# Two transfers of the first layer's up weights asked for later in the queue

**Profile.** How to read it: one execution, slowest core, us unless ns; L and a number is a source line. 1 busy time by engine, 2 the same in 40 slices (tenths; PEclk the granted TensorE clock), 3 DMA queues, 4 the chain that set the end, 5 groups by cost and what they waited for, 6 DMA issues and landing times.

```text
span 102.7 us, 1935 instructions; the slowest of 8 cores (99.9 to 102.7 us)
## 1 busy us (share of the span) xinstructions
PE 92.0 (90%) x618; PEld 61.5 (60%) x624; DVE 71.6 (70%) x252; ACT 63.4 (62%) x140; POOL 26.8 (26%) x56
## 2 busy tenths in 40 slices
PE   5979999948986999999999999999996999788991
PEld 2244574423542649325847488877795887378990
DVE  5288797949688596699984637868789641887531
ACT  4146339470397659976989797863488429595400
POOL 7349979808672004000000720420000000000000
PEclk9999999999999999999999999999999999999999
DMA  2899999999930000000000000000000000000001
GB/s 65 162 277 239 286 273 308 353 361 261 280 141 2 0 0 6 3 0 0 0 0 0 0 0 10 0 0 0 0 0 0 6 0 0 0 0 0 6 0 51
DMA packets 3433, 7.94 MB, mean 77 GB/s; under 512 B 544, under 2 KB 1472, under 8 KB 3296
## 3 DMA queue, kind: packets, MB, share of 16 engines
q1 hardware_dynamic: 3424, 7.82, 26.4%
HBM read 7.69 MB, written 0.13 MB: 76 GB/s over the span
## 4 chain that ended last, share of the span: by engine, by line
PE 55%; DMA 12%; ACT 9%; SPq 9%; DVE 8%; issue 5%; DVEq 0%; ACTq 0%
DMA W<-in_w 12%; PE bank L1021 10%; PE bank L1004 5%; PE bank L1093 4%; ACT L567 4%; PE bank L885 4%; PE bank L810 3%; PE bank L920 3%; PE bank L1066 2%; SPq L434 2%; SPq L438 2%; PE bank L896 2%; PE bank L909 2%; PE bank L814 2%; PE bank L946 2%
## 5 line engine op out<-in xcount | busy, mean ns | idle before, releaser
L1218 DVE TENSOR_REDUCE mx<-bank 128x16 f32<-128x512 f32 x18 | 12.0, 687 | 4.5 <-PE bank L814 3.4
L567 ACT ACT_TABLE_LOAD x9 | 11.5, 1283 | 0.2
L1021 PE MATMUL bank<-wdn,MID 128*128 128x256 f32 (+1 forms) x48 | 11.5, 382 | 0.1
L1021 PEld LDWEIGHTS bank<-wdn,MID 128*128 128x128 f32 (+1 forms) x48 | 8.8, 190 | 2.2 <-issue 0.8
L496 POOL TENSOR_SCALAR XN<-X,less_mean,rstd 128x128 f32<-128x128 f32 x18 | 8.9, 508 | 1.9 <-ACT rstd L580 1.7
L383 POOL TENSOR_SCALAR PX<-P 128x512 f32<-128x512 f32 x4 | 2.6, 658 | 24.9 <-DVE P L1286 22.9
L613 ACT ACTIVATE PT<-bank 128x512 f32<-128x512 f32 x16 | 8.3, 597 | 0.1
L1038 PE MATMUL bank<-idle 128*128 128x512 bf16 x21 | 7.1, 489 | 1.1 <-POOL idle L499 1.1
L810 PE MATMUL bank<-KR,QR 128*128 128x512 f32 x16 | 7.7, 511 | 0.1
L635 ACT ACTIVATE MID<-bank,bup 128x256 f32<-128x256 f32 (+1 forms) x12 | 5.2, 470 | 3.8 <-PE bank L1004 3.7
L1195 DVE BATCH_NORM_STATS2 stats<-bank 128x6 f32<-128x128 f32 x20 | 4.9, 290 | 3.6 <-PE bank L920 3.4
(11 more groups left out here) (193 smaller groups left out, 207.7 us busy)
## 6 DMA issues: line engine op xcount, KB each, us to landing
XBT<-in_x_t SPq DMA_DIRECT2D x4, 256.0 KB, 10.3
wdn<-in_w_down SPq DMA_DIRECT2D x1, 1024.0 KB, 15.3
W<-in_w SPq DMA_DIRECT2D x1, 848.0 KB, 12.0
X<-in_x SPq DMA_DIRECT2D x3, 256.0 KB, 7.5
wup<-in_w_up SPq DMA_DIRECT2D x1, 682.0 KB, 9.0
wdn<-in_w_dn SPq DMA_DIRECT2D x1, 576.0 KB, 16.8
wup<-in_w_up SPq DMA_DIRECT2D x1, 576.0 KB, 17.7
wdn<-in_w_tail SPq DMA_DIRECT2D x1, 384.0 KB, 16.3
```

Source lines behind the costliest of these rows:

```text
L567: act.preload_act_table_set(name)
L1021: ins = pe.matmul(bank[k][:, 2 * D * (g % 2):2 * D * (g % 2) + 2 * D], MID[0:rows_in, NF * g + f, 128 * j:128 * j + 128], wdn[0:rows_in, f ...
L1218: dve.tensor_reduce(mx[:, at, :], bank[k][:].rearrange("p (h k) -> p h k", h=H), AX_X, ALU.max)\
```

**Starting point.**

| what | value |
|---|---|
| time, median of 3 runs | 104.94 us (104.06 to 106.07) |
| the profiled execution's own time | 104.49 us |
| its slowest core (core 4): span | 102.7 us |
| span of cores 0 to 7 | 100.3, 101.4, 100.8, 101.7, 102.7, 99.9, 101.3, 101.2 us |
| busy on core 4 | TensorE 90%, VectorE 70%, ScalarE 62%, GpSimd 26% |
| granted TensorE clock | 1.0 of full speed on all cores |
| TensorE idle ahead of line 737 for a part of W | core 4: 1.4 us; core 0: 0.4 us; other cores: no TensorE wait listed there |
| issue to landing | wup (line 454) 9.0 us; last part of W 12.0 us |

**Task.**

```python
# x [4, 512, 128], ctx_1024 [4, 32, 128], 16 heads of 8
x = x + tanh(g_xattn[0]) * attention0(layernorm(x), ctx_1024, mask_if1)
# 8 experts choose 256 tokens each; W_up [4, 128, 341] is shared by pairs of experts
x = x + tanh(g_ffn[0]) * expert_ffn0(layernorm(x))     # silu(tokens @ W_up + b_up) @ W_down + b_down
x = x + tanh(g_xattn[1]) * attention1(ctx_1024, layernorm(x), mask_ik0)
# router of 16 experts, top 4, and 2 shared ones
x = x + tanh(g_ffn[1]) * expert_ffn1(layernorm(x))
```

**Change tried.** The load of wup (682 KB) and that of its bias bup (6 KB) move from ahead of the fifth part of W, two batches of raw rows, the last rows of x and the second mask to behind the last part of W. No transfer changes in size or form, and no other engine's list changes.

```diff
             rows(3)
-            sp.dma_start(wup[:].rearrange("p g f -> p (g f)"), w_up).then_inc(up_in, 16)
-            sp.dma_start(bup[:], b_up).then_inc(bup_in, 16)
             weights_part(CHOICE)
             raw_rows(1)
             rows(4)
             raw_rows(2)
             sp.dma_start(mask1[64:96, :], mask_t1).then_inc(mask_in[2], 16)
             weights_part(LAYER1)
+            sp.dma_start(wup[:].rearrange("p g f -> p (g f)"), w_up).then_inc(up_in, 16)
+            sp.dma_start(bup[:], b_up).then_inc(bup_in, 16)
             raw_rows(3)
```

**Effect.** Faster: a run takes 1.1% less time than it did.

| | time, median | ratio to the kernel before, 95% interval |
|---|---|---|
| before | 104.72 us (104.06 to 106.07, 4 runs) | |
| changed | 103.34 us (103.14 to 103.47, 4 runs) | 0.9886 (0.9846 to 0.9925) |
| changed, measured once more in a later sitting | 103.75 us (102.98 to 104.72, 10 runs), before 104.48 us | 0.9909 (0.9868 to 0.995) |

The kernel is faster by 0.9 to 1.1%, about 1 us. The ratios leave out executions whose time lay well above the others, in most of which a core's clock fell (the longest, 109.3 us, was one of the ten of the kernel that waits on bup); the medians don't. Where cores are averaged over executions, these are the ones that the ratio uses.

The account below looks back on a forecast made before the run. The prediction took the chain of waits through the last part of W, ahead of layer two's keys, to bound the slowest core. From about 1.2 us, capped near 1.0, it took 0.6: 104.94 - 0.6 = 104.3 us, range 103.3 to 105.2 us.

Parts of the forecast that it names:

- The place: Keys of layer two (line 737) on TensorE: wait 1.36 us for the last part of W, on the chain of waits.
- The transfer: Load queue: taking 682 KB of wup from ahead of W's last part frees about 2 to 2.4 us; the wait vanishes.
- No new wait: wup lands near 22.5 us, first read at 33.60 us; GpSimd's 3.16 us wait at line 528 ends at the same moment.
- the way to slower: Raw rows of batch 3 held back, GpSimd 1 to 2 us later behind line 528, TensorE waits at line 785: about 106 us.
- What one core gains: Slowest core: the 1.36 us wait vanishes, GpSimd's normalisation has some slack, so about 1.2 us gained, nothing later giving it back.
- The discount for the other cores: Core 3, without the wait, took 101.7 against 102.7 us: gain capped near 1.0 us, half to two thirds taken, 0.6 us.

**Why the prediction was right in its direction and half the size.**

- **The place.** I said that the keys of layer two, a product of TensorE in the middle of batch 0, wait 1.36 us for the last part of the small weights, and that this wait lies on the chain. The late landing of that part is the main cause, and it was shown twice. With only the 64 KB of key weights loaded earlier, and the up weights left in their early place, the kernel took 103.57 us, ratio 0.9928 (0.9894 to 0.9962); with every other load early and only the last part of the weights late, it took 104.33 us, ratio 0.9961 (0.9923 to 0.9999). The change gives 0.9886 (0.9846 to 0.9925) and, measured again, 0.9909 (0.9868 to 0.995). The late part was also no matter of one core: in the two traces of the kernel before, seven and four of the eight cores waited for it, with the product or with the loading of its weights into TensorE, 0.2 us or more; in the two of the changed kernel none did.
- **The transfer.** I took 682 KB at 277 to 361 GB/s for 2 to 2.4 us. By these rates it is 1.9 to 2.5 us, and the stretch from 7.7 to 10.3 us, with the transfer under way, had 239 GB/s, which would make it 2.9 us. The last part landed 2.4 us earlier in the mean of eight cores (18.9 against 21.3 us), so the step holds, and the wait vanished on every core.
- **No new wait.** Right: the up weights land at 20.4 to 22.6 us and are first read at 30.3 us or later. I had also expected the raw rows of batch 3 to come at the same moment. GpSimd's instruction on them (line 528) starts at 22.7 us in the mean of the eight cores in both traces of the changed kernel, at 22.6 and 22.2 us in the two of the kernel before: the same or a little later, and nothing near the 1 to 2 us of the way to slower that I had named. And I had taken GpSimd's wait for raw rows to be harmless. With those rows asked for ahead of the up weights that wait went from 2 to 3.9 us down to 0.3 us or less, and the kernel took 103.17 us, ratio 0.9915: nothing was gained.
- **What one core gains: mis-sized.** I said 1.2 us for the slowest core; it gained 1.78 us at the first up product (33.60 to 31.82 us) and 1.7 us in its span (102.7 to 101.0 us). 1.14 us is the copy of the keys coming earlier. The other 0.63 us is line 1231 on VectorE, which works on the row maxima: 0.36 instead of 0.99 us, because the late keys had put it behind a GpSimd product (line 422). The prediction had no term for this. The Trainium skill, page "SBUF — State Buffer", section "SBUF: two separate sides", says that VectorE instructions with two inputs in SBUF and GpSimd's share a pair of ports that goes to whoever starts first, for the whole instruction; the traces agree for line 1231, which has two such inputs: on 65 of 80 traced cores it started beside a GpSimd instruction and ended 0.07 to 0.18 us behind it, on the other 15 it took 0.23 or 0.24 us. In the mean of eight cores this second price is at least as large as the first: the copy of the keys came only 0.2 us sooner against the stage ahead of it, and the time from the copy to the first up product fell by 0.2 to 0.7 us.
- **The discount for the other cores: the step that failed.** I read in one execution that a core without the wait took 101.7 us, capped the gain at 1.0 us, and took 0.6 us of it, since in other executions the slowest core might be one without the wait. The ratios make the gain 0.95 us (0.9909) to 1.2 us (0.9886), all of the cap or a little more. That the cap came out near this was partly luck, as that core was not a floor. In the sittings that followed the slowest core of the kernel before had 102.6 to 103.0 us in the median and that of the changed kernel 102.0 us (101.6 us in its first measurement), and the cores in the mean went from 101.6 to 101.8 us down to 100.8 us. So the gain was not that of one core that happened to wait, and halving it had no ground. The landing varies from core to core and from execution to execution (20.7 to 22.5 us in two traces), so it is likely, though not shown execution by execution, that some core is late nearly each time and that the median of the slowest core pays for it. The time, 103.34 us, was at the lower end of the range, 103.3 to 105.2 us.
- **What stays open.** With the key weights alone early the gain is 0.7%; with the last part alone late 0.4% is left of it; the change gives 0.9 to 1.1%. The intervals allow that the late part is the whole of it, and also that the other loads, which come earlier with the change, have a share; by the middle values it would be up to a third or so. A wait on the up weights, put in ahead of the keys, left a ratio of 0.9962, and one on their bias 0.9918, though the bias landed at the mean moment at which the last part had landed before (21.3 us). The wait on the bias cost the cores 0.4 us in the mean (101.2 against 100.8 us), under half of what the change gives them, and the slowest core nothing that was measured. The rare late straggler, a core on which the part lands very late, may be what these waits lack; this was not shown.

**What to carry to other kernels.**

In one long queue of loads, order them by the moment of the first read, and look inside a bundle: here 64 KB out of 848 KB were read about 10 us before the 682 KB that stood in front of them (21.2 and 31.8 us on core 4). Look for the wait not only ahead of the matmul but also ahead of the loading of its weights. With a time that is the slowest of eight cores, a wait that only one core shows in a trace is a sample from all of them; the spans of the other cores in that one execution are no floor for the gain. A wait also has a second price, in what the delayed instruction then runs beside; here, in the mean of the cores, that price was at least as large as the wait.

**What the runs showed of the hardware.**

**VectorE behind GpSimd.** Line 1210 (32 x 512, one input) took 0.42 to 0.57 us when it started ahead of GpSimd's product KR (line 410), and 1.20 to 1.21 us when KR started 0.1 us ahead of it: 15 and 65 of the 80 cores in the ten traces. The first two rows are core 6, the next two core 4, both of the changed kernel:

```profile
27.21 0.42 DVE L1210 TENSOR_SCALAR shift<-TAB 32x512 bf16<-32x512 int32 x1
...
28.35 1.04 POOL L410 TENSOR_TENSOR KR<-W,kcol 128x512 fp32r<-128x512 f32 x1
```

```profile
27.79 1.05 POOL L410 TENSOR_TENSOR KR<-W,kcol 128x512 fp32r<-128x512 f32 x1
...
27.91 1.21 DVE L1210 TENSOR_SCALAR shift<-TAB 32x512 bf16<-32x512 int32 x1
```

Core 6 was the fastest, 99.5 us, and it is the core whose raw rows came latest, after 3.9 us of waiting on GpSimd. A GpSimd that comes early can make VectorE, and the core, slower: with the raw rows early on all cores, only 5% of the cores ended below 100.6 us, with the change 28 to 40%. The slowest core, and so the time, was not slower for it (103.17 us).

**The clock after an idle stretch.** In the kernel before with the raw rows of batch 3 asked for ahead of the last part of W, TensorE of core 0 did nothing for 2.98 us ahead of the keys' product, and its granted clock then fell to 0.50, the lower of its two levels (1.2 of 2.4 GHz). Columns: stretch, length, busy time of TensorE, weight loads, VectorE, ScalarE and GpSimd, granted clock, DMA share, GB/s.

```profile
22.00:23.00 1.00, 0.00 (x0) 0.00 (x0) 0.00 (x0) 0.02 (x1) 0.00 (x0) 1.00 0.99 302
23.00:24.00 1.00, 0.20 (x1) 0.20 (x2) 0.00 (x0) 0.00 (x0) 0.00 (x0) 1.00 0.94 320
24.00:25.00 1.00, 1.00 (x10) 0.25 (x9) 0.67 (x2) 0.00 (x0) 0.24 (x1) 0.76 1.07 239
25.00:26.00 1.00, 1.00 (x9) 0.17 (x2) 0.84 (x3) 0.00 (x0) 0.97 (x2) 0.50 1.01 198
26.00:27.00 1.00, 1.00 (x5) 1.00 (x6) 0.64 (x1) 0.00 (x0) 0.92 (x3) 0.50 1.04 224
27.00:28.00 1.00, 1.00 (x7) 1.00 (x7) 0.00 (x0) 0.00 (x0) 0.81 (x2) 0.53 0.96 279
```

The value products ran in 1.69 us there, 1.06 us on core 4 of the changed kernel. The clock of core 6 of the same run fell to 0.50 too, after 1.51 us of idle, that of core 4 did not after 1.87 us, so the length of the one wait doesn't decide it. In three sittings a core of the kernel before had a mean clock below 0.99 in 16 of 56 executions, of 105.1 to 108.0 us; of the changed kernel in none of 14. These are from different sittings, but the one with 11 such executions of 24 also measured the kernels with the wait on the up weights, with the key weights alone early and with the raw rows ahead of the up weights: none in 29. With the last part late again it was 1 in 10, against 4 in 13 for the kernel before beside it. So the change may also spare the kernel most of these executions. That the wait at the keys is what lowers the clock in them was not shown, as no such execution of the kernel before was traced, and what it is worth stands in none of the ratios above.
